# One copy of keys per head and chunk instead of one per head, in two attention stages of an eight-stage kernel

## The chip, the cores and the metric

The kernel runs on one core of a Trainium2 chip. A core has five engines that run side by side, each with its own stream of instructions: TensorE (PE: matmuls, and PEld: the weight loads ahead of them), VectorE (DVE), ScalarE (ACT), GpSimd (POOL) and SyncE (SP), which here does nothing but wait on semaphores and issue DMA transfers. On-chip memory (SBUF) has 128 partitions; matmul results go to PSUM. The metric is the device time of one execution in microseconds (us).

## The reference, cut to what matters

Eight residual layers act on `x` (64 sequences of 64 positions, 256 features) with a context of the same shape. Two of them are attentions with 16 heads of 16 features each, and the change is in both:

```python
x = x + _L1_xattn_ref(_layernorm(x), ctx, ctx, Wi, bi, Wf, bf, ln_scale)     # gated attention (mLSTM form)
#   qk = einsum('bhsd,bhtd->bhst', qh, kh) / sqrt(dh);  C = qk * D;  h = C / normalizer @ v;  a norm for each head
...
x = x + _L2_xattn_ref(_layernorm(x), ctx, Wq, bq, Wk, bk, Wv, bv, Wo, bo)    # softmax attention
#   K = ctx @ Wk.T + bk;  scores = einsum('bhsd,bhtd->bhst', Q, K) * scale;  softmax;  @ V;  @ Wo.T + bo
```

In the gated attention the keys are the context itself, in the softmax attention a projection of it. The layers come in the order L0 attention, L0 FFN, L1 attention, L1 FFN, L2 attention, L2 FFN, L3 attention, L3 FFN; the kernel runs them in this order with a barrier of all engines between stages.

## The kernel before, in words

The 4096 positions are 32 tiles of 128 (two sequences each), in 8 groups of 4 tiles (`G` = 4, `NG` = 8). Features lie in `KC` = 2 chunks of 128, each with `HC` = 8 heads of 16. `CT` holds the whole context turned, features on partitions.

Both attention stages share the class `Heads`. For the scores of a tile, `Heads.scores` multiplies turned queries (128 features of a chunk) with `KX`, an expanded copy of the keys: `KX[partitions, half, chunk, head, position]` is zero but for a block diagonal, in which the 16 partitions of head h hold that head's features in the head's own columns. So one matmul gives 8 heads' scores. `KX` has two halves, each for two tiles (`HG` = 256 positions). A half is filled by DMA, SBUF to SBUF: for each of the 8 head slots, 16 partitions x 2 chunks x 256 positions of fp32, 32 KB. The source is `CT` in the gated attention (function `keys`, L1154) and `KT`, the projected keys, in the softmax attention (`Heads.expand`, L995). Every DMA adds 16 to the semaphore `kx_in` of its half; PE waits at the first tile of each half (j = 0 and j = 2) until it stands at `g * 128 + 128` (L1003).

In the gated attention all DMAs are issued by SP in a fixed, unrolled order. First `rows_of_context(0)` (raw values `V`, 2 DMAs), keys of group 0 for both halves, and `decay_rows(0)`; then for each group g: `decay_rows(g)` (one store to DRAM, a wait until it has landed, 3 loads into `LT` and 2 into `R`, which PE needs for the decay matmuls of that group's tiles, L1415), and for g > 0 keys of half 0, the two `V` DMAs, keys of half 1. Keys of half 0 of group g wait until `4g - 2` tiles are scored, those of half 1 until `4g` are: only then is the half of `KX` free. PE's work is interleaved by slots, one tile a slot: decay of tile t, turning of tile t-2, scores of tile t-1, values of tile t-2.

In the softmax attention SP does for each group: wait, one DMA of the context chunk `CG` (L2368), wait until ACT has written `KT` (L2581), then the 16 key DMAs. ACT in turn overwrites `KT` for the next group only when `kx_in` of both halves says that all of the last group's have landed (L2578). PE makes the scores of the group's first tile three slots after `KT` is projected.

Of the kernel before, what the change touches and what calls it, by code (L numbers as in the profile page):

```python
# [14 lines left out]
P = 128  # L15
# [3 lines left out]
G = 4  # L19
NG = T // G  # L20
KC = D // P
# [3 lines left out]
NH, DH = 16, 16  # L25
# [883 lines left out]
HC = NH // KC  # L909
# [3 lines left out]
HG = G * P // 2  # L913
# [39 lines left out]
class Heads:  # L953
# [33 lines left out]
    def expand(self, sp, g, keys, free):  # L987


        for half in range(2):  # L990
            if free[half] is not None:
                sp.wait_ge(self.scored, free[half])
            for h in range(HC):
                rows = slice(h * DH, (h + 1) * DH)
                sp.dma_start(self.KX[rows, half, :, h, :], keys(rows, half)).then_inc(self.kx_in[half], 16)  # L995

    def free_after(self, sp, g):
        return [held(sp, g * G - 2) if later(g, 1) else None, held(sp, g * G)]
# [1 line left out]
    def scores(self, pe, g, w, j):  # L1000
        pe.wait_ge(self.s_taken, (g * G + j) * self.portions)
        if j % 2 == 0:
            pe.wait_ge(self.kx_in[j // 2], g * 128 + 128)  # L1003
        for c in range(KC):
            for b in range(2):
                at, key = (2 * j + b) * L, (2 * (j % 2) + b) * L
                mm = self.nc.tensor.matmul(self.psS[b * L:(b + 1) * L, c, :], self.QT[:, w, c, at:at + L],  # L1007
                                           self.KX[:, j // 2, c, :, key:key + L], start=True, stop=True,
                                           skip_group_check=True)
            if self.by_half and c == 0:  # L1010
                mm.then_inc(self.half_scored, 1)
        mm.then_inc(self.scored, 1)
# [39 lines left out]
def gated_attention(nc, io, X, CT, ident, identb, KX, VB, rows_dram):  # L1052
# [5 lines left out]
    with ExitStack() as ctx:  # L1058
        s = Scope(nc, ctx, "gatt")
        norm = Norm(nc, s, X)  # L1060
        heads = Heads(nc, s, ident, KX, VB, 3, True)
# [46 lines left out]
        with nc.Block() as block:  # L1108

            @block.sync  # L1110
            def _(sp):
                with nc.allow_non_contiguous_dma(reason="16 gates for each feature"):
                    for part, W in enumerate((WZ, WC, WV_)):
                        for n, name in enumerate(("Wi", "Wf")):
                            sp.dma_start(W[:, :, n * NH:(n + 1) * NH],
                                         io["L1_xattn_" + name][part * D:(part + 1) * D, :].rearrange(
                                             "(k p) h -> p k h", p=P)).then_inc(w_in, 16)
                sp.dma_start(gbias[0:NH, :], spread(io["L1_xattn_bi"], 1, 1)).then_inc(w_in, 16)
                sp.dma_start(gbias[NH:NG2, :], spread(io["L1_xattn_bf"], 1, 1)).then_inc(w_in, 16)
                sp.dma_start(lscale[:], spread(io["L1_xattn_ln_scale"], 0, P)).then_inc(w_in, 16)  # L1120
                sp.wait_ge(heads.set, 4)
                sp.wait_ge(kx_set, 1)
                c_dram = io["ctx_2048"].rearrange("b t d -> t b d")

                def rows_of_context(g):
                    for hp in range(2):
                        sp.dma_start(V2[hp * L:(hp + 1) * L], c_dram[:, g * BG:(g + 1) * BG, :]).then_inc(v_in, 16)

                def decay_rows(g):
                    w = g % 2  # L1130
                    sp.wait_ge(split, g + 1)
                    if g > 1:
                        sp.wait_ge(rows_in[w], (g // 2) * ROWS_IN)
                    sp.dma_start(rows_dram[w].rearrange("n p h t -> h n p t"), parts[:]).then_inc(rows_out, 16)
                    sp.wait_ge(rows_out, g * 16 + 16)
                    if g > 1:
                        sp.wait_ge(decayed, (g - 1) * G)
                    for p in range(3):
                        sp.dma_start(LT[MX_ROW + p * HC:MX_ROW + (p + 1) * HC, w].rearrange(
                            "h j c u t -> h (j c) (u t)"), rows_dram[w, 1, p].rearrange(  # L1140
                                "(x h) t -> h x t", h=HC)).then_inc(rows_in[w], 16)
                    for u in range(2):
                        for_u = rows_dram[w, 0].rearrange("p h (u t) -> u p h t", u=2)[u]
                        sp.dma_start(R[A_ROW + 3 * u:A_ROW + 3 * u + 3, w].rearrange("p j c h t -> p (j c h) t"),
                                     for_u).then_inc(rows_in[w], 16)

                def keys(g, half):
                    after = g * G - 2 + 2 * half
                    if after > 0:
                        sp.wait_ge(heads.scored, after)  # L1150
                    first = g * (G * P) + half * HG
                    for h in range(HC):
                        rows = slice(h * DH, (h + 1) * DH)
                        sp.dma_start(KX[rows, half, :, h, :], CT[rows, :, first:first + HG]).then_inc(  # L1154
                            heads.kx_in[half], 16)

                rows_of_context(0)
                keys(0, 0)
                keys(0, 1)
                for g in range(NG):  # L1160
                    decay_rows(g)
                    if g > 0:
                        keys(g, 0)
                        sp.wait_ge(v_copied, g * 2)
                        rows_of_context(g)
                        keys(g, 1)
# [1161 lines left out]
def softmax_attention(nc, io, X, CT, ident, KX, VB):  # L2328
# [4 lines left out]
    with ExitStack() as ctx:  # L2333
# [9 lines left out]
        heads = Heads(nc, s, ident, KX, VB)  # L2343
        Z = s.sb("Z", [P, G, D])
        ZT = s.sb("ZT", [P, KC, G * P])
        KT = s.sb("KT", [P, KC, G * P])
# [12 lines left out]
        with nc.Block() as block:  # L2359

            @block.sync
            def _(sp):
                def front(g, w):
                    at, vs, ks = (held(sp, v) for v in (g * (G * P), g * 2, g * 6 + 6))
                    free = heads.free_after(sp, g)

                    sp.wait_ge(v_used, vs)
                    sp.dma_start(CG[:], CT[:, :, bass.ds(at, G * P)]).then_inc(c_in, 16)  # L2368
                    sp.wait_ge(taken, ks)
                    heads.expand(sp, g, lambda rows, half: KT[rows, :, half * HG:(half + 1) * HG], free)  # L2370

                rounds(sp, lambda g, w: front(g, w) if is_group(g) else None, NG)

# [168 lines left out]
            def _(act):  # L2542
# [7 lines left out]
                def step(g, w):  # L2550
                    bg = g - 1
                    for i in range(G + 2):
                        if is_group(bg) and i >= 2:
                            j = i - 2
# [20 lines left out]
                        if is_group(g) and i == 2:  # L2575

                            for half in range(2):
                                act.wait_ge(heads.kx_in[half], g * 128)  # L2578
                            for e in range(KC):
                                act.wait_ge(used, g * 6 + 5 + e)  # L2580
                                nc.scalar.activation(KT[:, e, :], psG[:, e, :], ACT.Identity,  # L2581
                                                     bias=bk[:, e:e + 1]).then_inc(taken, 1)
# [928 lines left out]
```

## Time and profile before

| what | value |
|---|---|
| time, median of 3 runs | 2039.2 us (2038.57 to 2039.26) |
| the profiled execution | 2039.26 us |
| its span in the trace | 2041.1 us |
| PE busy | 1412.1 us (69%) |
| DVE busy | 1368.3 us (67%) |
| ACT busy | 1119.6 us (55%) |
| POOL busy | 497.3 us (24%) |
| packets of SP's DMA queue | 96268, 116.46 MB, 22.8% of 16 engines' span |
| gated attention, from the first scores to the last | 819.4 to 1009.5 us |
| softmax attention, the same | 1361.0 to 1613.4 us |

Busy time of PE, DVE and ACT is the time in which an instruction of the engine runs; the rest is waiting. SP is never counted as busy: its DMA instructions show in the timeline as "SPq", with the time for which one holds SP's instruction stream, which is not the time of the transfer. No part of the page tells alone what bounds a stage; that is read from the waits and the timeline of the stage.

### The profile page before, as it was taken

To read this page: it belongs to the slowest core of one execution; us is meant where nothing else is said; L and a number is where in the kernel's file an instruction comes from. 1 tells how busy PE (TensorE), PEld (TensorE's weight loads), DVE (VectorE), ACT (ScalarE), POOL (GpSimd) and SP (SyncE) were. 2 spreads that over 40 slices of the span, in tenths; PEclk is the share of its full clock that TensorE was granted. 3 is DMA by queue.
4 is the path that set the end of the run, shared out by engine and by line. 5 is a ranking of instruction groups with operands and counts; after the bars stand their busy time and mean duration, and the time that the engine had idled before them with its cause. 6 is when DMAs were issued, how large, how long until landed. Compare 5 with 4: busy or idle time off the path is not lost. (4 is left out here: it accounts for less than half of the span.)

```text
span 2041.1 us, 33234 instructions
## 1 busy us (share of the span) xinstructions
PE 1412.1 (69%) x11186; PEld 867.7 (43%) x11186; DVE 1368.3 (67%) x2850; ACT 1119.6 (55%) x1552; POOL 497.3 (24%) x903
## 2 busy tenths in 40 slices
PE   4429999999839984999716667469999737674111
PEld 3305555555527771444411333236565423343100
DVE  6647878877534535478867999635555467774896
ACT  4516777777711212666626898623434337875554
POOL 4412233333220005111003343200101001112663
PEclk9999999999959995999955666779999977777555
DMA  5652555555320002333210000011010120000111
GB/s 167 208 131 57 121 130 130 136 129 131 87 72 1 0 1 40 63 69 72 44 66 1 0 1 1 0 58 37 27 41 22 27 93 1 0 1 11 41 52 41
DMA packets 96386, 117.97 MB, mean 58 GB/s; under 512 B 29728, under 2 KB 82152, under 8 KB 91660
## 3 DMA queue, kind: packets, MB, share of 16 engines
q1 hardware_dynamic: 96268, 116.46, 22.8%
q8 instruction: 66, 1.08, 0.2%
q14 instruction: 52, 0.43, 0.1%
HBM read 80.07 MB, written 22.88 MB: 50 GB/s over the span
## 5 line engine op out<-in xcount | busy, mean ns | idle before, releaser
L610 DVE TENSOR_REDUCE ratt_nmax<-ratt_psS 128x2 f32<-128x512 f32 x512 | 318.6, 684 | 98.1 <-PE ratt_psS L502 96.0
L576 ACT ACTIVATE ratt_E<-ratt_psT 128x1024 f32<-128x1024 f32 x256 | 255.1, 1023 | 110.3 <-PE ratt_psT L524 110.2
L502 PE MATMUL ratt_psS<-ratt_K,ratt_Q 72*128 72x256 bf16 x1024 | 204.8, 284 | 42.3 <-DMA ratt_K<-context_parts 36.9
L524 PE MATMUL ratt_psT<-ratt_Q,ratt_K 75*128 75x256 bf16 x1024 | 196.6, 275 | 5.9 <-DMA ratt_Q<-ratt_rows 5.6
L537 PE MATMUL ratt_psO<-ratt_E,ratt_V 128*32 128x256 f32 x2048 | 138.8, 389 | 0.7 <-ACT ratt_E L576 0.7
L502 PEld LDWEIGHTS ratt_psS<-ratt_K,ratt_Q 72*128 72x128 bf16 x1024 | 80.1, 99 | 139.0 <-issue 67.1
L524 PEld LDWEIGHTS ratt_psT<-ratt_Q,ratt_K 75*128 75x128 bf16 x1024 | 99.8, 99 | 23.9 <-DMA ratt_Q<-ratt_rows 6.0
L3386 PE MATMUL final_psT<-final_identh,final_Z 128*128 128x128 f16 x64 | 8.2, 309 | 110.4 <-ACT final_Z L3420 110.4
L2188 PE MATMUL nffn_psH<-nffn_W,nffn_QT 128*128 128x512 bf16 x128 | 56.4, 591 | 28.2 <-ACT nffn_H L2267 19.4
L537 PEld LDWEIGHTS ratt_psO<-ratt_E,ratt_V 128*32 128x32 f32 x2048 | 53.8, 110 | 50.9 <-issue 28.1
L892 ACT COPY sffn_XS<-sffn_psG 128x512 f32<-128x512 f32 x8 | 4.7, 586 | 124.0 <-PE sffn_psG L841 124.0
L2845 PE MATMUL gffn_psG<-gffn_WG,gffn_QT 128*128 128x512 bf16 x128 | 52.1, 498 | 21.2 <-DVE gffn_H L2742 18.7
L2414 DVE TENSOR_REDUCE satt_mx<-satt_psS 128x16 f32<-128x1024 f32 x32 | 39.0, 1219 | 41.3 <-PE satt_psS L1007 41.3
L1007 PE MATMUL satt_psS<-heads_KX,satt_QT 128*64 128x512 f32 x256 | 62.5, 609 | 5.3 <-DMA heads_KX<-satt_KT 3.8
L2381 POOL TENSOR_TENSOR all_X<-all_X,satt_bo 128x1024 f32<-128x1024 f32 (+1 forms) x8 | 18.9, 2362 | 188.1 <-DVE all_X L2446 188.1
L2742 DVE SCALAR_TENSOR_TENSOR gffn_H<-gffn_psU,gffn_uwu,gffn_S 128x512 f32<-128x512 f32 x64 | 45.9, 745 | 28.0 <-ACT gffn_S L2917 27.3
L1007 PE MATMUL gatt_psS<-heads_KX,gatt_QT 128*64 128x512 f32 x256 | 64.3, 624 | 0.0
L2559 ACT COPY satt_AT<-satt_psF 128x256 f32<-128x256 f32 x32 | 11.9, 373 | 95.3 <-PE satt_psF L2496 95.3
L858 PE MATMUL sffn_psH<-sffn_XS,sffn_W 128*128 128x256 f32 x256 | 59.6, 393 | 3.8 <-ACT sffn_XS L892 3.8
L2218 PE MATMUL nffn_psO<-nffn_W,nffn_HT 128*128 128x256 bf16 x256 | 47.3, 348 | 19.1 <-DVE all_X L2107 17.8
L867 PE MATMUL sffn_psO<-sffn_W,sffn_H 128*128 128x256 f32 x256 | 57.4, 382 | 4.4 <-ACT sffn_H L902 4.4
L461 POOL TENSOR_TENSOR ratt_parts<-ratt_nmax,ratt_zero 128x16 bf16<-128x16 f32 x64 | 17.2, 268 | 175.4 <-DVE ratt_nmax L610 175.4
(472 smaller groups left out, 3703.8 us busy)
## 6 DMA issues: line engine op xcount, KB each, us to landing
ratt_Q<-z_parts SPq DMA_DIRECT2D x32, 576.0 KB
ratt_K<-context_parts SPq DMA_DIRECT2D x96, 192.0 KB
gatt_V<-in_ctx_dram SPq DMA_DIRECT2D x16, 512.0 KB, 6.5
z_parts<-prep_ZS SPq DMA_DIRECT2D x48, 128.0 KB, 2.7
context_parts<-prep_CS SPq DMA_DIRECT2D x48, 128.0 KB, 2.3
head_sums<-ratt_O SPq DMA_DIRECT2D x64, 72.0 KB
all_X<-in_x_dram SPq DMA_DIRECT2D x8, 512.0 KB
prep_C<-in_ctx_dram SPq DMA_DIRECT2D x8, 512.0 KB
```

The source lines that it names most:

```text
L502: mm = nc.tensor.matmul(psS[:, RING[h], c * D:(c + 1) * D], Q9[0:R, buf, h, k % 2, c * P:(c + 1) * P], K9[0:R, buf, h, k % 2, :], start=Tr ...
L524: mm = nc.tensor.matmul(psT[:, p % 2, e, c, :], K9[0:RM, buf, h, u, c * P:(c + 1) * P], Q9[0:RM, buf, h, u, :], start=True, stop=True)
L537: mm = nc.tensor.matmul(psO[32 * g:32 * g + 32, q, :], V9[:, b, c, q * 4 + g, :], E[:, 2 * b + q, g, c, :], start=(c == 0), stop=(c == KC ...
L576: nc.scalar.activation(E[:, 2 * b + p // 2, 2 * (p % 2):2 * (p % 2) + 2], psT[:, p % 2], ACT.Exp, scale=SCALE).then_inc(exped, 1)
L610: nc.vector.tensor_reduce(nmax[:, k % 2, h, :], psS[:, RING[h]].rearrange("p (c t) -> p c t", c=2), AX.X, ALU.max, negate=True).then_inc(m ...
L858: mm = nc.tensor.matmul(psH[:, f % 2, ff, :], W1[:, k, c * P:(c + 1) * P], XS[:, k, :], start=(k == 0), stop=(k == KC - 1))
L867: mm = nc.tensor.matmul(psO[:, b, :], H[:, c, b * P:(b + 1) * P], W2[:, c, :], start=(c == 0), stop=(c == FC - 1))
L1007: mm = self.nc.tensor.matmul(self.psS[b * L:(b + 1) * L, c, :], self.QT[:, w, c, at:at + L], self.KX[:, j // 2, c, :, key:key + L], start= ...
L2188: nc.tensor.matmul(psH[:, j % 2, cols], QT[:, g % 2, k, j * P:(j + 1) * P], W1[:, k, cols], start=(k == 0), stop=False)
L2218: mm = nc.tensor.matmul(psO[:, j % 2, 0:D], HT[:, j % 2, n, :], W2[:, n, :], start=(n == 0), stop=(n == FF // P - 1))
L2742: v.scalar_tensor_tensor(H[:, g % 2, j, h * HALF:(h + 1) * HALF], psU[:, h, :], uwu[:, g % 2, j:j + 1], S[:, h, :], ALU.mult, ALU.mult).th ...
L2845: nc.tensor.matmul(psG[:, h, :], QT[:, g % 2, k * G + j, :], WG[:, k, cols], start=(k == 0), stop=(k == KC - 1))
```

## The change: what it does

Each key DMA is split in two, one for each chunk. `KX[rows, half, :, h, :]` (16 partitions x 2 x 256) becomes `KX[rows, half, c, h, :]` (16 partitions x 256, 16 KB) for c = 0 and 1, all 8 heads of chunk 0 first, then those of chunk 1. The bytes, their places and the waits ahead of them stay; the thresholds on `kx_in` double (128 to 256), since twice as many DMAs count on it. PE still waits for all of a half before its first scores.

```diff
@@ Heads.expand (softmax attention)
-            for h in range(HC):
-                rows = slice(h * DH, (h + 1) * DH)
-                sp.dma_start(self.KX[rows, half, :, h, :], keys(rows, half)).then_inc(self.kx_in[half], 16)
+            for c in range(KC):
+                for h in range(HC):
+                    rows = slice(h * DH, (h + 1) * DH)
+                    sp.dma_start(self.KX[rows, half, c, h, :], keys(rows, c, half)).then_inc(self.kx_in[half], 16)
@@ Heads.scores
-            pe.wait_ge(self.kx_in[j // 2], g * 128 + 128)
+            pe.wait_ge(self.kx_in[j // 2], g * 256 + 256)
@@ gated_attention, keys(g, half) on SP
-                    first = g * (G * P) + half * HG
-                    for h in range(HC):
-                        rows = slice(h * DH, (h + 1) * DH)
-                        sp.dma_start(KX[rows, half, :, h, :], CT[rows, :, first:first + HG]).then_inc(
-                            heads.kx_in[half], 16)
+                    for c in range(KC):
+                        for h in range(HC):
+                            rows = slice(h * DH, (h + 1) * DH)
+                            first = g * (G * P) + half * HG
+                            sp.dma_start(KX[rows, half, c, h, :], CT[rows, c, first:first + HG]).then_inc(
+                                heads.kx_in[half], 16)
@@ softmax_attention, front(g, w) on SP
-                    heads.expand(sp, g, lambda rows, half: KT[rows, :, half * HG:(half + 1) * HG], free)
+                    heads.expand(sp, g, lambda rows, c, half: KT[rows, c, half * HG:(half + 1) * HG], free)
@@ softmax_attention, ACT ahead of writing KT
-                                act.wait_ge(heads.kx_in[half], g * 128)
+                                act.wait_ge(heads.kx_in[half], g * 256)
```

SP's instructions in the gated attention, two groups in the middle of the stage, before (x8 is eight in a row, the sizes are partitions x pieces x elements):

```order
L1154 DMA heads_KX<-all_CT 16x2x256 x8
L1127 DMA gatt_V<-in_ctx_dram 64x8x256 x2
L1154 DMA heads_KX<-all_CT 16x2x256 x8
L1134 DMA decay_rows<-gatt_parts 64x6x128
L1139 DMA gatt_LT<-decay_rows 8x8x128 x3
L1144 DMA gatt_R<-decay_rows 3x64x64 x2
L1154 DMA heads_KX<-all_CT 16x2x256 x8
```

and in the changed kernel, in the same place:

```order
L1156 DMA heads_KX<-all_CT 16x256 x16
L1128 DMA gatt_V<-in_ctx_dram 64x8x256 x2
L1156 DMA heads_KX<-all_CT 16x256 x16
L1135 DMA decay_rows<-gatt_parts 64x6x128
L1140 DMA gatt_LT<-decay_rows 8x8x128 x3
L1145 DMA gatt_R<-decay_rows 3x64x64 x2
L1156 DMA heads_KX<-all_CT 16x256 x16
```

Nothing has changed places: every row of 8 key DMAs has become one of 16, and the `V` and decay DMAs between them stand behind twice as many. The start of SP's part of the softmax attention, with what goes (-) and what comes (+):

```order
-L2368 DMA satt_CG<-all_CT 128x2x512
-L995 DMA heads_KX<-satt_KT 16x2x256 x16
-L2368 DMA satt_CG<-all_CT 128x2x512
-L995 DMA heads_KX<-satt_KT 16x2x256 x16
+L2363 UNCONDITIONAL_BRANCH
+L2370 DMA satt_CG<-all_CT 128x2x512
+L996 DMA heads_KX<-satt_KT 16x256 x32
+L2370 DMA satt_CG<-all_CT 128x2x512
+L996 DMA heads_KX<-satt_KT 16x256 x32
```

Here the 16 in a row were both halves of one group; they are 32 now, ahead of the next group's `CG`. The instructions of the other engines are the same in number and order.

## Rows read from the trace of the kernel before

**Rows 1.** The page's costliest groups, both score matmuls: busy, mean ns | idle before, releaser

```profile
L1007 PE MATMUL satt_psS<-heads_KX,satt_QT 128*64 128x512 f32 x256 | 62.5, 609 | 5.3 <-DMA heads_KX<-satt_KT 3.8
...
L1007 PE MATMUL gatt_psS<-heads_KX,gatt_QT 128*64 128x512 f32 x256 | 64.3, 624 | 0.0
```

**Rows 2.** What touches heads_KX: the key DMAs' issues, ns min/median/max, first and last start

```profile
L1154 SPq DMA_DIRECT2D heads_KX<-all_CT x128: 607/607/1310, 791.6 to 994.3; - x128
L995 SPq DMA_DIRECT2D heads_KX<-satt_KT x128: 585/593/1231, 1354.3 to 1592.3; - x128
```

**Rows 3.** Timeline of SP in mid gated attention: start, us, instruction, how many

```profile
856.22 5.28 SPq L1154 DMA_DIRECT2D heads_KX<-all_CT  x8
861.54 1.32 SPq L1127 DMA_DIRECT2D gatt_V<-in_ctx_dram  x2
867.10 5.89 SPq L1154 DMA_DIRECT2D heads_KX<-all_CT  x8
873.09 0.63 SPq L1134 DMA_DIRECT2D decay_rows<-gatt_parts  x1
...
876.52 1.54 SPq L1144 DMA_DIRECT2D gatt_R<-decay_rows  x2
881.78 5.48 SPq L1154 DMA_DIRECT2D heads_KX<-all_CT  x8
```

**Rows 4.** Timeline of PE there: scores of tiles 8 and 12, counted from 0

```profile
870.52 1.94 PE L1007 MATMUL gatt_psS<-heads_KX,gatt_QT 128*64 128x512 f32 x8
...
896.10 1.94 PE L1007 MATMUL gatt_psS<-heads_KX,gatt_QT 128*64 128x512 f32 x8
```

**Rows 5.** Lines L3044, L2989, L1119, L1139: issues of other DMAs

```profile
L3044 SPq DMA_DIRECT2D summaries<-setups_SUM x1: 517/517/517, 1656.4 to 1656.4; - x1
...
L2989 SPq DMA_DIRECT2D late_SM<-summaries x16: 574/615/642, 1658.4 to 1962.0; - x16
...
L1119 SPq DMA_DIRECT2D gatt_gbias<-in_L_xattn_bf_dram x1: 415/415/415, 770.1 to 770.1; - x1
...
L1139 SPq DMA_DIRECT2D gatt_LT<-decay_rows x24: 268/293/308, 804.7 to 978.1; - x24
```

**Rows 6.** Timeline of SP at the start of the gated attention

```profile
791.58 10.62 SPq L1154 DMA_DIRECT2D heads_KX<-all_CT  x16
802.24 0.65 SPq L1134 DMA_DIRECT2D decay_rows<-gatt_parts  x1
```

**Rows 7.** Timeline of PE there: first decay matmuls and first scores

```profile
812.84 1.06 PE L1415 MATMUL gatt_psA<-gatt_R,gatt_LT 94*128 94x512 bf16 x2
...
819.37 3.62 PE L1007 MATMUL gatt_psS<-heads_KX,gatt_QT 128*64 128x512 f32 x8
```

**Rows 8.** Timeline of PE at its end: scores of tiles 23, 24, 28 and 30

```profile
967.40 1.94 PE L1007 MATMUL gatt_psS<-heads_KX,gatt_QT 128*64 128x512 f32 x8
...
971.95 1.94 PE L1007 MATMUL gatt_psS<-heads_KX,gatt_QT 128*64 128x512 f32 x8
...
991.33 1.94 PE L1007 MATMUL gatt_psS<-heads_KX,gatt_QT 128*64 128x512 f32 x8
...
1003.77 1.94 PE L1007 MATMUL gatt_psS<-heads_KX,gatt_QT 128*64 128x512 f32 x8
```

**Rows 9.** Timeline of SP in the softmax attention: keys of groups 0 and 1

```profile
1354.28 10.63 SPq L995 DMA_DIRECT2D heads_KX<-satt_KT  x16
...
1380.85 10.63 SPq L995 DMA_DIRECT2D heads_KX<-satt_KT  x16
```

**Rows 10.** Timeline of PE there: scores of tiles 0 and 4, projection from CG

```profile
1361.01 2.64 PE L1007 MATMUL satt_psS<-heads_KX,satt_QT 128*64 128x512 f32 x8 [3.83 <-DMA heads_KX<-satt_KT]
...
1394.99 1.94 PE L1007 MATMUL satt_psS<-heads_KX,satt_QT 128*64 128x512 f32 x8
...
1409.96 3.60 PE L2474 MATMUL satt_psG<-satt_CG,satt_WK 128*128 128x512 f32 x8
```

**Rows 11.** Two stretches: us, busy (x) of PE, PEld, DVE, ACT, POOL; clock; DMA share, GB/s

```profile
812.00:822.00 10.00, 6.33 (x19) 2.12 (x18) 6.21 (x20) 2.81 (x4) 3.66 (x7) 0.50 0.07 11
870.00:921.00 51.00, 47.40 (x448) 25.22 (x448) 39.07 (x97) 35.45 (x59) 7.65 (x14) 1.00 0.36 71
```

## The prediction, written before the changed kernel ran

> **What bounds the kernel now.** I began with the page's costliest groups, to see whether the score matmuls wait for keys. In the gated attention they never sit idle; in the softmax attention 3.8 us of their idle time ends with a key DMA [rows 1]. So `KX` arrives in time nearly everywhere, and the question is how much later it may come. The answer on `heads_KX` comes next: a key DMA holds SP for 607 ns in the gated attention and 593 ns in the softmax attention, 128 times each [rows 2]. The change makes that 256 times each and moves no byte more, so its price is SP's time, and the timelines say where SP has time to spare.
>
> In the middle of the gated attention, PE does one group in 896.10 - 870.52 = 25.58 us [rows 4]. There the granted clock is 1.00 (the level of 2.4 GHz) and PE is busy 47.4 of 51 us [rows 11]: PE bounds this part. SP's work for a group is keys 5.28, `V` 1.32, keys 5.89, decay rows 873.09 to 878.06 = 5.0 (half of it the wait for the store to land), some 17.5 us [rows 3]; it idles 8 us, waiting for tiles to be scored. In the softmax attention SP issues 10.6 us of keys in the 34 us between scores of tiles 0 and 4 [rows 9, 10], and has more room.
>
> **How long the new DMA holds SP** decides everything. Eight old ones take 5.28 us, 0.65 apart, so between two instructions lie about 0.04 us [rows 2, 3]. The trace has no issue of 16 partitions x 256 fp32 without a middle dimension. Nearest rows [rows 5]: among copies whose rows run over 64 partitions, L3044 has no middle dimension and takes 517 ns, L2989 has one (4 pieces) and takes 615; and L1119, 16 partitions of one element each, takes 415. The old keys at 607 fit L2989, so dropping the dimension may bring them near L3044. From above the cost is bounded by 607 (nothing is saved), from below by 293, the shortest repeated issue in the stage (L1139). I take 517, the row of 1 KB pieces, against one other row: 16 key DMAs then hold SP 16 x 0.56 = 9.0 us where 8 held it 5.3. The DMAs' landing takes about 1.5 us after the last issue: in the softmax attention half 0 is issued by 1354.28 + 5.3 = 1359.6 and the scores start at 1361.01 [rows 9, 10].
>
> The price of an issue can be set beside a rule of the Trainium skill. Rows 2 and 9 show a queue of 16 issues that lasts 10.6 us while the last data are in some 1.5 us later: here issuing is the long part. The Trainium skill ("DMA: Bandwidth & Descriptors", "Issuing engines are not separate DMA queues") calls the time on the sequencer that initiates a DMA "usually small relative to the DMA itself". By that rule the sum would be 0; by the rows it is the sum below. The rows decide.
>
> **The sum, part by part.**
>
> Start of the gated attention. SP issues 16 key DMAs from 791.58 to 802.20, then decay rows from 802.24 [rows 6], in 5.0 us and landed 1.5 later: 808.7. PE's first decay matmul, which needs them, starts at 812.84 [rows 7]: 4.1 us of slack. The 32 new ones take 17.9 us, 7.3 more. The stall is 7.3 - 4.1 = 3.2; some of it may be made up, since the other engines run on meanwhile. I take +3.
>
> Middle. SP's group becomes 9.0 + 1.3 + 9.0 + 5.0 + 0.1 for gaps = 24.4 us against PE's 25.58. Of the three runs of eight in rows 3, two are stretched (5.48 and 5.89 instead of 5.28), 0.27 on average; at 16 it could be 0.5 a run, and the group 25.4. SP has then hardly any idle time left, but hides. What queues behind the keys: `V` of the group, not needed before the group's values; and decay rows of the next, needed a slot or two before that group starts, several us later than now but still ahead. I take +1 for a group or two that go over.
>
> End of the gated attention. With no front work left PE does the seventh group (tiles 24 to 28) in 991.33 - 971.95 = 19.4 us [rows 8], faster than SP's new round. Half 1 of group 6 is released when tile 23 is scored, 967.40 + 1.94 = 969.3; + 9.0 + decay rows 5.0 + half 0 of group 7 9.0 + landing 1.5 = 993.8, and tile 28 wants it at 991.33: +2.5. Half 1 of group 7 then lands at 992.3 + 1.3 + 9.0 + 1.5 = 1004.1, before tile 30's 1003.77 + 2.5: no more.
>
> Start of the softmax attention. PE already waits for group 0's half 0 [rows 10], so all 9.0 - 5.3 = +3.7 is on the path. Later groups: keys start at 1380.85, half 0 is there at 1380.85 + 9.0 + 1.5 = 1391.4 and wanted at 1394.99; both halves are issued by 1398.9, and the `CG` behind them is wanted at 1409.96 [rows 9, 10]. These are hidden; without that cover each of the seven would cost up to 3.7.
>
> Sum: 3 + 1 + 2.5 + 3.7 = 10.2 us. The profiled execution took 2039.26 us, 0.06 over the median of the runs, so both give 2049.4.
>
> **The rivals.**
>
> *The issue is not shorter (607 ns).* 16 DMAs take 10.4 us. For it: the instruction is of the same kind, still 16 partitions, and each old duration is 607 almost to the nanosecond [rows 2]. Against: the pair in rows 5. Start: 20.8 - 10.6 - 4.1 = +6.1. SP's round is 10.4 + 1.3 + 10.4 + 5.0 + 0.1 = 27.2 us, over 25.58, so SP bounds the stage: after a first round that uses up the slack (+1), four of +1.6 to +2.6 (stretched), then the seventh, 27.2 against 19.4, +7.8; some of the start is made up. That is 20 to 26, and +5.1 in the softmax attention: 2064 to 2071, I say 2067.
>
> *The issue is shorter still (about 415 ns, as L1119).* 16 take 7.3 us; start 14.6 - 10.6 = 4.0 < 4.1, nothing; the round is 21.0, hidden; at the end 969.3 + 7.3 + 5.0 + 7.3 + 1.5 = 990.4 < 991.33, nothing; softmax attention 7.3 - 5.3 = +2.0. 2041.3.
>
> *Not slower: the issue's time goes with the pieces it describes.* An old DMA has 16 x 2 = 32 pieces of 1 KB, a new one 16. If the time halves to 0.29 us, 16 new ones take 16 x 0.33 = 5.3 us, what 8 took; everything stays as it is, 2039.3. It decides at the start of the softmax attention: up to 290 ns nothing is late, above it each 10 ns more is 0.16 us. For it: L1139 at 293. Against: L1139 describes 8 x 8 = 64 pieces in those 293 ns, twice as many as a key DMA at 607, so pieces don't set the time. A gain is excluded: PE needs all 16 anyway, and the landing of 1.5 us could shorten by tenths alone. The Trainium skill ("Perfetto Trace Analysis", "DMA Instruction — HWDGE (DVE, Sync)") says that the profiled time of such an instruction includes the generation of all its descriptors, which speaks for this rival; the comparison of L1139 with the keys goes against it.
>
> *The clock.* The stage starts at a granted clock of 0.50 (1.2 GHz), where a tile's scores take 3.62 us instead of 1.94 [rows 4, 7, 11]. If stalls of PE brought that level back for one stretch of 51 us, its 47.4 us of PE work would take up to 47 more: 2090 or so. Against: stalls of 3 us are few, and PE has idled longer before 819 than it would later.
>
> **How the numbers follow.** Forecast (issue of about 0.47 to 0.56 us): 0.42, with its own range 2043 to 2055. Not shorter: 0.29. Shorter still: 0.20. Not slower: 0.05. Clock: 0.04. The predicted time is the forecast's, 2049.4. The range goes from 2040.5, which leaves out the not-slower case, to 2071, which leaves out the clock and a little of the first rival. 0.2% is 4.1 us, about what a measurement can tell from no change. Slower by more: nearly all of the forecast (0.40), the first rival and the clock, 0.73. Within 0.2%: 0.20 + 0.04 + 0.02 = 0.26. Faster: 0.01.
>
> **What would show it.** The median issue of the key DMAs: 517 ns or near. SP's 32 key DMAs at the start of the gated attention in about 18 us, and PE's first decay matmul near 816 with a DMA named as what it waited for. No such wait in the middle, tiles 8 and 12 still 25.6 us apart; one of 2 to 3 us at tile 28. In the softmax attention the first scores' wait for `heads_KX` grown from 3.8 to about 7.5 us. I am wrong if the issue is at 607 (then look for PE waiting at the first tile of every group), or if waits sit on `CG` or on the decay rows in mid-stage.

## The result, and the profile of the changed kernel

| | before | changed |
|---|---|---|
| median of 4 runs each, one chip | 2039.2 us (2038.6 to 2040.6) | 2073.4 us (2069.8 to 2077.8) |
| ratio | 1 | 1.0174, 95% interval 1.0153 to 1.0194 |
| profiled execution, span | 2039.3, 2041.1 us | 2076.9, 2075.0 us |
| gated attention, from clearing `KX` to the last scores | 240.4 us | 268.9 us |
| softmax attention, from the first key DMA to the last scores | 259.1 us | 264.9 us |

The change costs 34.1 us. The forecast was 10.2, and the time lies outside its range, 2.4 us above the upper end. By stages: +28.5 us in the gated attention, +5.8 in the softmax attention, within 3 us of nothing in each part around them. The first view is again that of costliest groups (busy time, mean ns | idle time ahead of them, and what ended most of it):

```profile
L1008 PE MATMUL gatt_psS<-heads_KX,gatt_QT 128*64 128x512 f32 x256 | 68.1, 656 | 15.2 <-DMA heads_KX<-all_CT 15.2
...
L1008 PE MATMUL satt_psS<-heads_KX,satt_QT 128*64 128x512 f32 x256 | 63.3, 616 | 11.1 <-DMA heads_KX<-satt_KT 8.8
```

Against [rows 1]: where the score matmuls of the gated attention waited for nothing, they now wait 15.2 us for key DMAs, and in the softmax attention 8.8 instead of 3.8. The cause stands in the next view, all instructions on `heads_KX` (ns min/median/max, first and last start), against [rows 2]:

```profile
L1156 SPq DMA_DIRECT2D heads_KX<-all_CT x256: 581/589/1651, 789.2 to 1024.0; - x128
...
L996 SPq DMA_DIRECT2D heads_KX<-satt_KT x256: 512/589/1832, 1381.6 to 1636.5; - x128
```

A DMA of half the bytes and without the middle dimension holds SP for 589 ns, where the old one held it for 607. Twice as many of them is nearly twice the time. The timeline of SP (start, us, instruction, count), the start of the stage and then a group in its middle:

```profile
789.22 20.50 SPq L1156 DMA_DIRECT2D heads_KX<-all_CT  x32
809.77 0.65 SPq L1135 DMA_DIRECT2D decay_rows<-gatt_parts  x1
...
890.50 10.58 SPq L1156 DMA_DIRECT2D heads_KX<-all_CT  x16
901.12 1.35 SPq L1128 DMA_DIRECT2D gatt_V<-in_ctx_dram  x2
902.51 10.10 SPq L1156 DMA_DIRECT2D heads_KX<-all_CT  x16
912.72 0.65 SPq L1135 DMA_DIRECT2D decay_rows<-gatt_parts  x1
915.15 0.97 SPq L1140 DMA_DIRECT2D gatt_LT<-decay_rows  x3
916.17 1.56 SPq L1145 DMA_DIRECT2D gatt_R<-decay_rows  x2
917.78 10.41 SPq L1156 DMA_DIRECT2D heads_KX<-all_CT  x16
```

From one half 0 to the next SP needs 917.78 - 890.50 = 27.3 us, and it no longer pauses: each line starts where the one ahead ends, but for the 1.8 us in which the store of the decay rows lands. All its rounds from group 1 to group 7 take 27.3 to 29.0 us. In [rows 3] it idled in front of both halves. That the idling is gone is seen in SP's waits too (us in total, times, longest), first before, then changed:

```profile
SPq L1154 <- PE gatt_psS L1007: 52.0, 14, 7.7
```

```profile
SPq L1156 <- PE gatt_psS L1008: 13.1, 3, 12.7
```

Of 52.0 us in 14 waits for a free half, 13.1 in 3 are left, and 12.7 of them are the one ahead of group 1's keys, before the rounds begin. PE pays for it. Its timeline in the changed kernel: first decay matmuls, first scores, then the first tile of six groups (two are left out), with the idle time ahead in brackets:

```profile
817.39 1.03 PE L1417 MATMUL gatt_psA<-gatt_R,gatt_LT 94*128 94x512 bf16 x2 [7.52 <-DMA gatt_R<-decay_rows]
...
821.44 2.55 PE L1008 MATMUL gatt_psS<-heads_KX,gatt_QT 128*64 128x512 f32 x8
...
873.71 3.51 PE L1008 MATMUL gatt_psS<-heads_KX,gatt_QT 128*64 128x512 f32 x8 [2.11 <-DMA heads_KX<-all_CT]
...
902.45 1.94 PE L1008 MATMUL gatt_psS<-heads_KX,gatt_QT 128*64 128x512 f32 x8 [1.31 <-DMA heads_KX<-all_CT]
...
986.32 3.48 PE L1008 MATMUL gatt_psS<-heads_KX,gatt_QT 128*64 128x512 f32 x8 [3.71 <-DMA heads_KX<-all_CT]
...
1014.41 3.34 PE L1008 MATMUL gatt_psS<-heads_KX,gatt_QT 128*64 128x512 f32 x8 [4.24 <-DMA heads_KX<-all_CT]
```

Groups 2 to 7 each begin with such a wait: six waits, which are the 15.2 us of the first fence. They lie 28.7, 27.1, 28.3, 28.5 and 28.1 us apart, where [rows 4] have 25.58 and the last, from tile 24 to 28, took 19.4 [rows 8]. SP sets these distances: its line of half 0 above ends at 890.50 + 10.58 = 901.08, and the tile starts at 902.45, 1.37 us later. In all six groups the tile starts 1.36 to 1.39 us behind the end of that line, whatever PE did before.

The waits alone are less than the loss. One reason, in the account of PE's time, is the clock: behind waits of 2.1, 3.7 and 4.2 us a tile's scores took 3.3 to 3.5 us instead of 1.94 (not behind all: the one of 1.3 us here left 1.94). Windows show it (us, busy and count of PE, PEld, DVE, ACT, POOL; granted clock; DMA share, GB/s), to be set beside [rows 11]:

```profile
870.00:921.00 51.00, 43.75 (x392) 22.39 (x391) 34.08 (x79) 32.61 (x53) 4.33 (x9) 0.97 0.34 68
972.00:1036.00 64.00, 49.04 (x480) 29.15 (x482) 38.68 (x72) 37.24 (x59) 2.50 (x5) 0.87 0.28 55
```

In the same 51 us PE does 392 matmuls instead of 448. The mean granted clock is 0.97 there and 0.87 at the end of the stage (0.96 in the last 38 us of the stage before), so the fall to the lower level (1.2 GHz) is short each time. Where SP sets the pace such a fall adds nothing to the round: it takes the place of waiting.

In the softmax attention SP takes 32 keys in a row and PE's first scores wait 8.80 us:

```profile
1381.56 20.44 SPq L996 DMA_DIRECT2D heads_KX<-satt_KT  x32
1402.05 0.70 SPq L2370 DMA_DIRECT2D satt_CG<-all_CT  x1
```

```profile
1393.26 3.36 PE L1008 MATMUL satt_psS<-heads_KX,satt_QT 128*64 128x512 f32 x8 [8.80 <-DMA heads_KX<-satt_KT]
```

Against [rows 9, 10] the wait grew by 5.0 us, and the tile behind it took 0.7 us longer (3.36 instead of 2.64).

### The profile page after: what moved, and what is told of

It reads as the page before. It is cut to its first block and busy times, and to the rows that moved or that the text cites. A ratio compares the mean times of both kernels' runs of the same rounds, so it can differ in the third digit from the quotient of the medians.

```text
span 2075.0 us, 33469 instructions
## 1 busy us (share of the span) xinstructions
PE 1414.2 (68%) x11165; PEld 872.5 (42%) x11186; DVE 1367.7 (66%) x2850; ACT 1119.1 (54%) x1552; POOL 496.5 (24%) x903
## 3 DMA queue, kind: packets, MB, share of 16 engines
q1 hardware_dynamic: 100364, 116.48, 22.3%
## 5 line engine op out<-in xcount | busy, mean ns | idle before, releaser
L1008 PE MATMUL gatt_psS<-heads_KX,gatt_QT 128*64 128x512 f32 x256 | 68.1, 656 | 15.2 <-DMA heads_KX<-all_CT 15.2
L537 PEld LDWEIGHTS ratt_psO<-ratt_E,ratt_V 128*32 128x32 f32 x2048 | 53.8, 110 | 50.9 <-issue 28.1
L1260 DVE SCALAR_TENSOR_TENSOR gatt_PB<-gatt_psS,gatt_PB 128x512 f32<-128x512 f32 x64 | 43.1, 689 | 42.8 <-PE gatt_psS L1008 41.2
L2744 DVE SCALAR_TENSOR_TENSOR gffn_H<-gffn_psU,gffn_uwu,gffn_S 128x512 f32<-128x512 f32 x64 | 46.0, 744 | 27.3 <-ACT gffn_S L2919 26.5
```

What stands on the lines that cost most here:

```text
L537: mm = nc.tensor.matmul(psO[32 * g:32 * g + 32, q, :], V9[:, b, c, q * 4 + g, :], E[:, 2 * b + q, g, c, :], start=(c == 0), stop=(c == KC ...
L2744: v.scalar_tensor_tensor(H[:, g % 2, j, h * HALF:(h + 1) * HALF], psU[:, h, :], uwu[:, g % 2, j:j + 1], S[:, h, :], ALU.mult, ALU.mult).th ...
```

## The experiments

The theory after the result (A): each key DMA holds SP for about 0.6 us; in the gated attention SP's round passes PE's, and SP sets the pace. Its rivals: every added DMA costs the same wherever it is (B); what costs is twice as many DMAs, their landings and semaphore writes, whoever issues them (C); PE's one wait for both chunks (D); PE waits on more, smaller DMAs, or they land later (E); and the place of the decay rows behind the keys. Ratios are against the kernel before on the same chip, with 95% intervals.

**One stage each.** In the first kernel only `keys` of the gated attention is split, in the second only `Heads.expand`:

```diff
+        self.full = 256 if by_half else 128      # by_half: the gated attention; second kernel: 128 if by_half else 256
...
-            pe.wait_ge(self.kx_in[j // 2], g * 128 + 128)
+            pe.wait_ge(self.kx_in[j // 2], g * self.full + self.full)
```

> The key DMAs are split by chunk in the gated attention alone; the softmax attention is as before. Theory A (SP's issue time bounds the gated stage: 16 issues of some 0.64 us per half make SP's round 27 to 28.5 us against PE's 25.6): +23 to +29 us over before, PE waiting for heads_KX at the first tile of groups 2 to 7. Theory B (every extra DMA costs the same wherever it is, 34 us over 256 extra DMAs = 0.13 us each): +17 us.

> The key DMAs are split by chunk in the softmax attention alone. Theory A (only the first group's half 0 is on the path, 8 more issues of 0.63 us): +5 to +6 us, the one wait for heads_KX grown from 3.8 to 9 us, none later. Theory B (0.13 us for every extra DMA): +17 us.

Gated alone: 2069.3 us, 1.0140 (1.011 to 1.017); its stage 267.6 us, +27.2, the softmax stage 259.3 as before; six waits for keys again, 13.6 us. Softmax alone: 2045.8 us, 1.0024 (1.0008 to 1.0039); its stage +5.9, the wait 8.8 us, the gated stage 239.6. The two add up to the change; by B each would have cost 17. In the softmax attention only the first group pays: the longer wait and the slower tile behind it are 5.7 of the 5.9 us, and no later group waits for keys.

**Half the addition.** Heads 0 to 3 are split, heads 4 to 7 not: 12 DMAs for a half instead of 16 or 8.

```diff
+                if h < HC // 2:
+                    for c in range(KC):
+                        sp.dma_start(self.KX[rows, half, c, h, :], keys(rows, half)[:, c]).then_inc(self.kx_in[half], 16)
+                else:
+                    sp.dma_start(self.KX[rows, half, :, h, :], keys(rows, half)).then_inc(self.kx_in[half], 16)
...                                       # the same in keys of the gated attention; thresholds 192 for 128
```

> In both stages only heads 0 to 3 are split by chunk: 12 key DMAs a half instead of 8 or 16. Theory A (threshold: SP's round is 12 x 0.64 x 2 + 1.3 + 5.0 + 0.7 = 22.4 us, under PE's 25.6): +0.7 at the start, +0.3 to 1 at the end of the gated attention, +2.5 at the start of the softmax attention, together +3 to +5 us. Theory B (cost in proportion to the number of DMAs): half of the full split, +17 us.

2046.8 us, 1.0032 (1.0016 to 1.0047): 6.9 us for half the added DMAs, of which 2.7 in the gated attention and 3.5 in the softmax attention. That is above the 3 to 5 that A gave; the interval, 3.3 to 9.6 us, takes in part of it. The gated attention is where the two theories part: a cost for each DMA would be half of 27 to 28 us there, and it is a tenth. In the round that starts at 855.80 SP works 22.3 us and still waits for a free half ahead of both. So most of the cost begins between 12 and 16 DMAs, as it does if the threshold is where SP's round gets longer than PE's.

**The issue by itself.** Behind the whole kernel a block of SP issues 8 DMAs of each of 14 shapes and waits for them between shapes.

```diff
+                for r in range(8):
+                    sp.dma_start(two(T1[0:16, r])[:, :, 0:256], CT[0:16, :, r * 256:r * 256 + 256]).then_inc(done, 16)
+                ...
+                for r in range(8):
+                    sp.dma_start(T1[0:16, r, 0:256], CT[0:16, 0, r * 256:r * 256 + 256]).then_inc(done, 16)
+                ...
```

> The kernel before, and behind it a block in which SP issues 8 DMAs each of 14 shapes, with a wait for all to land between shapes, to read the issue time by shape: 16x2x256, 16x256, 16x512, 16x2x16, 8x256, 8x2x256, 32x256, 64x256, 128x256, 128x2x256 (all SBUF to SBUF), 16x256 to DRAM and from DRAM, 16x2x256 to DRAM and from DRAM. If the issue follows the number of dimensions, 16x256 is about 0.1 us under 16x2x256 (the step that the prediction took from 615 and 517 ns); if it follows the pieces, 16x2x256, 16x512 and 128x256 differ widely; if it follows the partitions or the engines that they spread over, 8x256 and 128x256 differ from 16x256 and the middle dimension does nothing. The changed kernel's 589 ns against 607 speaks for the last.

Rows of SP, ns min/median/max. In this order: inside SBUF 16 partitions x 2 x 256 (the old key DMA), 16 x 256 (the new one), 16 x 512, 8 x 256, 128 x 256; then 16 x 256 to and from DRAM, and 16 x 2 x 256 to and from DRAM.

```profile
L3475 SPq DMA_DIRECT2D probe_T<-all_CT x8: 607/607/1023, 2042.8 to 2047.9; - x8
L3479 SPq DMA_DIRECT2D probe_T<-all_CT x8: 577/589/591, 2049.9 to 2054.3; - x8
L3483 SPq DMA_DIRECT2D probe_T<-all_CT x8: 527/589/591, 2056.1 to 2060.4; - x8
L3491 SPq DMA_DIRECT2D probe_T<-all_CT x8: 645/646/757, 2068.7 to 2073.7; - x8
L3507 SPq DMA_DIRECT2D probe_T<-all_CT x8: 498/601/602, 2095.6 to 2100.0; - x8
...
L3515 SPq DMA_DIRECT2D probe_rows<-all_CT x8: 361/420/422, 2109.9 to 2113.1; - x8
L3519 SPq DMA_DIRECT2D probe_T<-probe_rows x8: 308/416/422, 2114.7 to 2118.1; - x8
L3523 SPq DMA_DIRECT2D probe_more<-all_CT x8: 592/592/657, 2120.2 to 2124.8; - x8
L3527 SPq DMA_DIRECT2D probe_T<-probe_more x8: 587/592/592, 2126.8 to 2131.2; - x8
```

The same two numbers, 607 and 589, without the kernel around them. The bytes do not matter (16 x 256 and 16 x 512 both 589), and from 16 partitions up their number hardly does (16 and 128: 589 and 601). With 16 partitions the middle dimension costs 18 ns inside SBUF and 172 to 176 ns where one end is in DRAM. So the pair from which the prediction drew its price, L3044 and L2989, compared something that is small in a copy inside SBUF: both have `summaries` in DRAM at one end.

**The keys from DRAM.** The gated attention is split as in the change, but reads its keys from a copy of `CT` that was stored in DRAM ahead of the stage. The same 256 DMAs with the same destinations, and a price of 420 ns instead of 589. The store is extra work outside the stage.

```diff
+                sp.dma_start(kd, CT[:]).then_inc(stored, 16)
...
-                        sp.dma_start(KX[rows, half, :, h, :], CT[rows, :, first:first + HG]).then_inc(
...
+                    for c in range(KC):
+                        for h in range(HC):
+                            ...
+                            sp.dma_start(KX[rows, half, c, h, :], kd[rows, c, first:first + HG]).then_inc(
+                                heads.kx_in[half], 16)
```

> Gated attention alone is split, all 16 DMAs a half on SP as in e1, but their source is a copy of the context in DRAM, stored once in a block of its own ahead of the stage (some 20 us more, outside the stage). The probe read 420 ns for 16x256 out of DRAM against 589 between places in SBUF. Theory A: SP's round is 2 x 16 x 0.46 + 1.3 + 5.0 + 0.7 = 21.8 us, under PE's 25.6, so the stage from SP's first key DMA to the last scores is back within 2 us of before's 218 us and no wait for heads_KX is left in it. Theory C (the number of DMAs): it stays 28 us longer.

The issue by the view of `heads_KX`, and one run of 16 in SP's timeline:

```profile
L1167 SPq DMA_DIRECT2D heads_KX<-keys_in_dram x256: 308/420/1711, 800.5 to 1007.8; - x128
```

```profile
865.10 7.25 SPq L1167 DMA_DIRECT2D heads_KX<-keys_in_dram  x16
```

The gated attention takes 242.1 us, 1.7 more than before instead of 28.5, and waits for keys once, 0.4 us. Twice as many DMAs, as many bytes, hardly a loss. The kernel as a whole took 2062.6 us, 1.0099 (1.0082 to 1.0116). In its profile, 16.2 us over the span before, 8.6 lie ahead of the stage, where the copy to DRAM is; about 6 more are spread behind the stage, and their cause is open.

**The same DMAs on two queues.** SP issues chunk 0, GpSimd chunk 1, with a semaphore of its own; the rest is the gated split. The two kernels differ in where GpSimd's code has the keys of half 0: behind the norm and the splitting of decay rows of the next group, or ahead of them.

```diff
+                for g in range(NG):
+                    ...
+                    if g > 1:
+                        keys(g - 1, (0,))     # second kernel alone: half 0 ahead of the norm
+                    ...                       # norm and split of rows of group g
+                    if g > 1:
+                        keys(g - 1)           # second kernel: keys(g - 1, (1,))
```

> Gated attention alone is split; its chunk 0 DMAs are issued by SP (8 a half, as many as before), its chunk 1 DMAs by GpSimd's queue on a semaphore of their own. The DMA engines see the same 256 key DMAs as in e1. Theory A (SP's issue time was the bound): the gated stage is back near its old length, +0 to +5 us over before, if GpSimd issues 16 a group in time. Theory C (twice as many DMAs, landings and semaphore writes are what costs, whoever issues them): the +29 us of e1 stay.

> As e5, but GpSimd issues its 8 key DMAs of half 0 ahead of the normalisation of the next group instead of behind it; in e5 they were issued some 10 us after the half was free (840.8 against 829.0) and PE waited for them. Theory A (SP's issue time was the bound of e1): with the queue's own place mended, the gated stage from the clearing of KX to the last scores is within 4 us of before's 240 us. Theory C (twice as many DMAs cost by themselves): it stays near e1's 267 us.

The first missed: 2078.9 us, 1.0163 (1.0131 to 1.0195), gated attention 277.6. Its rows of SP, GpSimd and PE in one group:

```profile
829.03 5.09 SPq L1157 DMA_DIRECT2D heads_KX<-all_CT  x8
...
840.84 7.79 POOL L1217 DMA_DIRECT2D heads_KX<-all_CT  x16
...
846.67 3.30 PE L1010 MATMUL gatt_psS<-heads_KX,gatt_QT 128*64 128x512 f32 x8 [4.59 <-DMA heads_KX<-all_CT]
```

SP issued its chunk at 829.03, as soon as the half was free; GpSimd, with its next group's norm ahead in its own order, at 840.84, 11.8 us later. PE waits for both, 25.8 us at the first tiles of six groups, and the stage is longer by 37.2 us where A had expected 0 to 5 if GpSimd issued in time. The second kernel moves that one call; its row in the view of `heads_KX`, and GpSimd's timeline:

```profile
L1217 POOL DMA_DIRECT2D heads_KX<-all_CT x128: 484/484/720, 799.0 to 993.2; - x128
```

```profile
832.73 3.91 POOL L1217 DMA_DIRECT2D heads_KX<-all_CT  x8 [13.60 <-PE gatt_psS L1010]
```

2039.1 against 2041.1 us, 0.9987 (0.9973 to 1.0001), gated attention 239.7. All 256 key DMAs are there, with the changed kernel's bytes and destinations, and nothing is lost. That rules out the number of DMAs (B, C) and their bytes as the cause in the gated attention. The DMAs went through two queues here; with all of them on SP's queue the kernel that reads from DRAM lost hardly anything either. Between the two kernels only the place of an issue in GpSimd's order differs, and it decides.

**Issues that nothing waits for.** The kernel before, with 8 more DMAs behind the keys of each half, 16 partitions x 2 x 8 elements to DRAM: SP's time is taken, the keys themselves stay as they were.

```diff
+                    for h in range(HC):
+                        sp.dma_start(spare[(g * 2 + half) * HC + h, :, :, 0:8], CT[0:16, :, first + 8 * h:first + 8 * h + 8]).then_inc(
+                            more, 16)
```

> The kernel before with its 8 key DMAs a half as they were, and behind each 8 in the gated attention 8 more DMAs of 16x2x8 elements (1 KB each) to a scratch place in DRAM that no engine waits for until the stage's end. The probe read 592 ns for that shape. Nothing of the keys is changed, only SP's time. Theory A: SP's round is that of e1, so the stage grows by 18 to 25 us (a little less than e1's 27, since the keys themselves come ahead of the extra issues). Theory E (PE waits on more, smaller key DMAs, or they land later): 0 to 3 us.

2077.3 us, 1.0166 (1.0138 to 1.0195), gated attention 274.2, +33.8: more than the 18 to 25 expected. The spare DMAs of 1 KB held SP for 592 ns each, as the probe's of 32 KB did. SP's timeline, then the waits of PE and ScalarE in the stage:

```profile
865.73 6.19 SPq L1156 DMA_DIRECT2D heads_KX<-all_CT  x8
871.95 5.04 SPq L1159 DMA_DIRECT2D spare<-all_CT  x8
877.03 1.33 SPq L1129 DMA_DIRECT2D gatt_V<-in_ctx_dram  x2
...
884.57 5.88 SPq L1159 DMA_DIRECT2D spare<-all_CT  x8
890.91 0.62 SPq L1136 DMA_DIRECT2D decay_rows<-gatt_parts  x1
...
895.90 5.29 SPq L1156 DMA_DIRECT2D heads_KX<-all_CT  x8
```

```profile
PE gatt_psO L1043 <- issue: 15.8, 6, 3.4
PE gatt_psA L1421 <- DMA gatt_R<-decay_rows: 10.5, 4, 6.4
...
ACT heads_VB L1484 <- DMA gatt_V<-in_ctx_dram: 22.5, 6, 7.2
```

The round shown is the longest, 30.2 us (865.73 to 895.90); the six lie between 28.4 and 30.2 and sum to 4.8 us more than the changed kernel's, which is most of the 5.3 us between the two stages. Loading SP is enough to lose as much, with the keys' own DMAs left as they were: A, not E. No wait for keys is left: they are ahead of the spare DMAs, so what comes late is what is behind, the decay rows and `V` (PE's 15.8 us, which name no releaser, are ahead of the values, behind ScalarE's copy of `V`, and that copy waits for the DMA). The expectation had taken the order for a gain, and it was none. The bound stays, its name in the waits changes with the order.

**The order and the semaphores.** Two edits of the changed kernel: the first group's decay rows between its two halves of keys; and a semaphore for each chunk, which PE waits for just ahead of that chunk's matmuls.

```diff
                 keys(0, 0)
+                decay_rows(0)
                 keys(0, 1)
...                                       # and decay_rows(g) in the loop for g > 0 alone
```

```diff
-        if j % 2 == 0:
-            pe.wait_ge(self.kx_in[j // 2], g * 256 + 256)
         for c in range(KC):
+            if j % 2 == 0:
+                pe.wait_ge(self.kx_in[j // 2][c], g * 128 + 128)
```

> The changed kernel with the decay rows of group 0 issued between the keys of half 0 and half 1 instead of behind both. It takes away the start term alone (PE's first decay matmul waits for rows queued behind 32 key DMAs). Theory A: PE's start is 3 to 4 us earlier, and since SP's rounds then run from the scores of tile 1, all of it is kept: 30 us over before instead of 34. If the start term is absorbed later, no difference to the changed kernel.

> The changed kernel with a semaphore for each half and chunk: PE waits for chunk 0's 8 DMAs before chunk 0's matmuls and for chunk 1's before chunk 1's. Theory A: SP issues as many DMAs as before, so its rounds still bound the gated stage; only a chunk's matmuls (1 us) move ahead of the last DMA: 30 to 34 us over before. Theory D (PE loses the time because it waits for all 16 of a half before it starts): most of the 34 us come back, since 8 DMAs of a half are there as early as before.

The order: 2072.7 us, 1.0145 (1.0128 to 1.0162), gated attention 263.8, 5.1 less than the changed kernel's. So the keys ahead of the first decay rows cost about 5 us at the start, and the other 23 stay. The semaphores: 2076.3 us, 1.0172 (1.0153 to 1.0192), gated attention 268.5, the same as the changed kernel. A wait by chunk can't help where SP has no time left. D holds a little at the start of the softmax attention alone: that stage is 1.5 us shorter than the changed kernel's (263.4 us).

**Where the softmax attention could gain.** If the issues ahead of its first scores are the price, sharing them makes the kernel before faster: for group 0, half 0, SP issues heads 0 to 2, ScalarE 3 to 5, GpSimd 6 and 7.

```diff
-            for h in range(HC):
+            for h in range(3 if isinstance(g, int) and g == 0 and half == 0 else HC):
...
+                for h in range(6, HC):
+                    nc.gpsimd.dma_start(KX[rows, 0, :, h, :], KT[rows, :, 0:HG]).then_inc(heads.kx_more, 16)
...
+                                for h in range(3, 6):
+                                    act.dma_start(KX[rows, 0, :, h, :], KT[rows, :, 0:HG]).then_inc(heads.kx_in[0], 16)
```

> The kernel before, with the 8 key DMAs of the softmax attention's first half issued from three queues: heads 0 to 2 by SP, 3 to 5 by ScalarE, 6 and 7 by GpSimd. By the theory that this half's issues are on the path, the first scores' wait of 3.8 us goes to about 0.7 us and the kernel is 3 us faster; if the wait is for the landing alone, nothing changes.

```profile
1352.75 7.50 SPq L996 DMA_DIRECT2D heads_KX<-satt_KT  x11
...
1352.76 2.25 ACTq L2600 DMA_DIRECT2D heads_KX<-satt_KT  x3
1353.04 1.25 POOL L2399 DMA_DIRECT2D heads_KX<-satt_KT  x2 [14.32 <-ACT satt_KT L2594]
...
1356.65 1.94 PE L1013 MATMUL satt_psS<-heads_KX,satt_QT 128*64 128x512 f32 x8 [1.01 <-DMA heads_KX<-satt_KT]
```

2037.6 against 2041.1 us, 0.9980 (0.9968 to 0.9991), and the softmax stage 3.5 us shorter. The wait of 3.83 us in [rows 10] is 1.01. It is the one kernel of this study whose interval lies wholly below the kernel before, by 0.2% (12 runs against 23). The three engines issue side by side within 0.3 us of each other.

## Why the prediction was wrong, step by step

**How long the new DMA holds SP: the failed step.** The prediction took 517 ns from L3044 [rows 5] and measured 589, 607 in the old form. The 90 ns that it gave to the middle dimension are 18 in a copy inside SBUF. L3044 was the nearest row by its shape and not by its ends: it stores to DRAM, and L2989, which it was compared with, loads from there; L1119 and L1139, the row of the lower bound, load from DRAM too. The only rows shown with both ends in SBUF were the keys themselves [rows 2], and these said 607 and 593. The working from 517 then put SP's round at 24.4 to 25.4 us against PE's 25.58, a margin of at most 5%, less than the uncertainty of the price: 16 times 0.07 us, twice a round, is 2.3 us, and the round came out at 27.3 to 29.0. The weak point was not the spread of the bounds but the chance: the forecast's own side of the threshold was given 0.42 and the other 0.29, on one pair of rows.

**Start of the gated attention: +3.** The first decay matmul came 7.0 us later, counted from clearing `KX`, with the decay rows named as what it waited for (7.52 us): the mechanism was right, its size followed the 20.50 us for 32 DMAs instead of 17.9, and the rows landed 2.6 us after SP's last issue (814.81 to 817.39) instead of 1.5, so that there was less slack than 4.1 us. By the first scores 2.6 us were made up, as the prediction allowed for; +4.4 is left there.

**Middle: +1.** From tile 0 to 8 it was +1.1, and from 8 to 24 +11.2. This is the largest part of the error. The first rival had it: "SP bounds the stage", rounds of 27.2 us, waits at the first tile of every group. Its terms of +1.6 to +2.6 a round were a bit small (+1.5 to +3.2), because issues far above the median stretched SP's rounds beyond 27.2 us, to 29.0 at most; the lower clock behind the waits isn't the reason, as PE followed SP at the same 1.4 us with it and without.

**End: +2.5 at tile 28, nothing at tile 30.** Measured +8.7 from tile 24 to 28 (the rival said +7.8) and +3.0 from there to the end of tile 31. The second was missed by forecast and rival: half 1 was not waited for, but `V` of the group was, and some tiles ran at the lower clock (3.34 and 2.92 us instead of 1.94).

**Softmax attention: +3.7.** Measured +5.8; the rival said +5.1. That later groups hide their keys was right: the split of this stage alone cost 5.9 us, 5.7 of it in the wait and the tile at the start.

**`V` and the decay rows: "not needed before the group's values", "still ahead".** In the middle of the changed kernel this held, at its end it didn't. The values of groups 6 and 7 waited for ScalarE's copy of `V`, and the decay matmuls of group 7 for their rows (PE's timeline, then a wait of ScalarE):

```profile
996.21 1.47 PE L1044 MATMUL gatt_psO<-heads_VB,gatt_PT 128*64 128x34 f32 x32 [2.09 <-issue]
...
1004.50 0.60 PE L1417 MATMUL gatt_psA<-gatt_R,gatt_LT 94*128 94x512 bf16 x2 [1.37 <-DMA gatt_R<-decay_rows]
...
1024.39 1.93 PE L1044 MATMUL gatt_psO<-heads_VB,gatt_PT 128*64 128x34 f32 x32 [2.45 <-issue]
...
ACT heads_VB L1480 <- DMA gatt_V<-in_ctx_dram: 3.5, 2, 1.9
```

The last of these, 2.45 us, is most of the +3.0 behind tile 28. The kernel with spare DMAs shows 15.8 and 10.5 us for `V` and decay rows once the keys are served first. With SP as the bound, what is behind has no slack.

**The rivals.** "Not shorter" was right as a mechanism, place and sign, and gave 2064 to 2071; the time is 2.4 us beyond, which the +3.0 behind tile 28 more than covers. "Shorter still" needed 415 ns: that is what a DRAM end gives (416 to 420), and there it was true that hardly anything is lost (+1.7 us in the stage). "Not slower" fell, and so did the price for each piece that could have carried it: the issue's time does not follow the pieces described, 16 x 256 and 128 x 256 being 589 and 601 ns. The clock rival named a real effect at about a tenth of its size: short falls behind waits, no whole stretch. The scores of the four slow tiles took 5.5 us more in the gated attention than at the upper level, and after three of the four PE had to wait for SP's next DMAs anyway.

On the rule from the Trainium skill ("DMA: Bandwidth & Descriptors", "Issuing engines are not separate DMA queues") that the sequencer's time is "usually small relative to the DMA itself", the prediction sided with the rows, and rightly: by the rule nothing would be lost, and 34.1 us were. The same section says that initiating DMAs on several engines saves only that sequencer time. The runs agree: with half of them on GpSimd the gated attention is back at 239.7 us, and since the sequencer was the bound, this "only" is the whole loss of 28.5.

## What to carry to other kernels

Sum up, for the engine that issues the DMAs, all issues of one round of the loop at their measured price (about 0.6 us for the copies here), waits on landings too, and set the sum against the round of the engine that computes: in this stage 12 DMAs a half stayed below it and cost 2.7 us, 16 went above it and cost 28.5. Above it each further issue costs its full time. A stage whose first result waits for the issues pays for each of them even where the later rounds have room. Take the price of an issue from a row with the same two ends (SBUF or DRAM), before the shape; and where the sum lies within a few per cent of the threshold, give both sides their price and forecast the side that the row of the same ends supports. When DMAs are spread over engines, look where in its order the second engine comes to them.

## What the runs showed of the hardware

- How long a DMA holds SP depended in these shapes on its ends and its dimensions, not on its bytes: 589 ns inside SBUF with 16 or 32 KB, 416 to 420 ns with one end in DRAM, but 592 ns there with a middle dimension, at 32 KB and at 1 KB. Eight partitions took longer (646) than 16 (589). That is no rule for every shape: L1139, from DRAM with a middle dimension, took 293 ns [rows 5]; why is open. GpSimd spent 484 ns on the same 16 x 256 copy, ScalarE's queue 732 (median of three DMAs of the old form).
- Some issues are far longer, up to 1651 ns in the gated attention of the changed kernel and 1832 in its softmax attention. There are 17 over 900 ns among its 512 key DMAs and 8 among the 256 of the kernel before. All of them overlap in time a packet of the DMA queue named "instruction", as only 49 of the 512 and 27 of the 256 do. That is a coincidence in time; no run here tests it.
- A wait of PE of 2 to 4 us was followed by scores at the lower clock, 3.3 to 3.5 us a tile instead of 1.94, in three of the six waits; the other three, of 1.3 to 2.5 us, were not.
